# A two-layer cross-attention kernel: new order of work on every engine, new PSUM banks, some copies on another engine, and columns turned through a zero-step operand

**Profiler page.** The page is one execution under the profiler, slowest core; times in us unless marked ns, Lnnn a source line. Parts: engine busy times, 40 slices in busy tenths (PEclk is TensorE's granted clock), DMA queues, the critical chain, the costliest instruction groups (busy, mean ns, idle before and its releaser), DMA issues.

```text
span 69.5 us, 1405 instructions; the slowest of 8 cores (68.1 to 69.5 us)
## 1 busy us (share of the span) xinstructions
PE 63.7 (92%) x434; PEld 58.2 (84%) x434; DVE 49.4 (71%) x184; ACT 40.2 (58%) x128; POOL 30.9 (44%) x51
## 2 busy tenths in 40 slices
PE   4949999999999996999999999999999999999920
PEld 4939997889879984999899999999989898988800
DVE  0043786499999849636719999989988894987450
ACT  0733025883997999997998873026030684486200
POOL 5134033538388229969892350559985000000000
PEclk9999999999999999999999999999999999999999
DMA  0777999999989720000000000000000000002534
GB/s 0 192 162 245 308 304 318 311 297 307 286 300 308 302 80 5 0 0 0 0 9 0 0 0 0 0 0 5 0 0 9 0 5 0 0 0 100 202 137 165
DMA packets 3991, 7.57 MB, mean 109 GB/s; under 512 B 400, under 2 KB 1680, under 8 KB 3984
## 3 DMA queue, kind: packets, MB, share of 16 engines
q1 hardware_dynamic: 3552, 6.70, 30.5%
q10 hardware_dynamic: 432, 0.79, 3.7%
HBM read 6.44 MB, written 1.05 MB: 108 GB/s over the span
## 4 chain that ended last, share of the span: by engine, by line
PE 78%; ACT 6%; DMA 5%; DVE 5%; issue 1%; DVEq 0%
PE bank L665 26%; PE bank L808 6%; PE bank L658 6%; PE bank L660 6%; PE bank L659 5%; DMA first<-in_all 5%; PE bank L764 4%; PE bank L865 3%; PE bank L848 3%; PE bank L859 3%; PE bank L672 3%; PE bank L836 3%; PE bank L795 3%; PE bank L801 3%; DVE X L1207 2%; PE bank L778 2%
## 5 line engine op out<-in xcount | busy, mean ns | idle before, releaser
L665 PE MATMUL bank<-xT,A 128*128 128x256 f32 x32 | 7.7, 383 | 0.0
L665 PEld LDWEIGHTS bank<-xT,A 128*128 128x128 f32 x32 | 5.8, 190 | 0.9 <-issue 0.3
L672 PE MATMUL bank<-zeros 128*128 128x128 f32 x22 | 5.2, 424 | 1.0 <-POOL zeros L282 1.0
L310 POOL TENSOR_TENSOR rstd<-wide_var,nhalf 128x4 f32<-128x4 f32 x4 | 4.2, 1056 | 4.0 <-DVE wide_var L1086 3.9
L542 ACT ACTIVATE prob<-bank,nmax 128x128 f32<-128x128 f32 x16 | 5.7, 375 | 0.1
L672 PEld LDWEIGHTS bank<-zeros 128*128 128x128 f32 x22 | 4.9, 331 | 1.0 <-POOL zeros L282 1.0
L325 POOL TENSOR_TENSOR prob<-prob,ri 128x512 f32<-128x512 f32 x4 | 4.2, 1042 | 3.2 <-DVE ri L1142 3.2
L377 POOL TENSOR_TENSOR X<-O,bias_row 128x512 f32<-128x512 f32 x4 | 5.0, 1286 | 0.7 <-ACT bias_row L419 0.7
L419 ACT ACTIVATE xT<-bank 128x512 f32<-128x512 f32 x6 | 3.6, 597 | 2.7 <-PE bank L836 2.7
L306 POOL TENSOR_TENSOR rstd<-wide_var,nhalf 128x2 f32<-128x2 f32 x4 | 2.9, 727 | 4.5 <-DVE wide_var L1070 4.5
L1207 DVE SCALAR_TENSOR_TENSOR X<-bank,ri,X 128x256 f32<-128x256 f32 x8 | 3.7, 484 | 1.7 <-PE bank L865 1.6
(11 more groups left out here) (149 smaller groups left out, 192.9 us busy)
## 6 DMA issues: line engine op xcount, KB each, us to landing
YV<-in_all SPq DMA_DIRECT2D x4, 256.0 KB, 9.5
X<-in_all SPq DMA_DIRECT2D x3, 256.0 KB, 9.1
value_w<-in_all SPq DMA_DIRECT2D x2, 384.0 KB, 10.8
out<-X SPq DMA_DIRECT2D x3, 256.0 KB, 2.2
row<-in_all SPq DMA_DIRECT2D x1, 640.0 KB, 13.8
WqT<-in_all ACTq DMA_DIRECT2D x2, 257.0 KB, 7.2
turned<-in_all SPq DMA_DIRECT2D x1, 512.0 KB, 14.5
Y1T<-in_all SPq DMA_DIRECT2D x1, 512.0 KB, 16.1
```

Of the source, the lines that this page charges most:

```text
L310: pool.tensor_tensor(rstd[g][:, PER:STATS], wide_var[g][:, PER:STATS], nhalf[:], ALU.pow).then_inc(yv_rooted, 1)
L665: last = pe.matmul(dst, lhsT, rhs, start=(k == 0), stop=(k == len(terms) - 1))
L672: pe.matmul(unused, zeros[:], zeros[:], start=True, stop=True)
```

**Old kernel.**

- time, median of 3 runs: 71.86 us (71.68 to 72.05)
- profiled execution: span of the slowest core: 69.5 us (all cores 68.1 to 69.5)
- TensorE (PE) busy: 63.7 us, 92% of the span, 434 instructions
- VectorE (DVE) busy: 49.4 us, 71%
- ScalarE (ACT) busy: 40.2 us, 58%
- GpSimd (POOL) busy: 30.9 us, 44%
- share of PE in the chain that ended last: 78%
- granted TensorE clock: 1.00 on this core in every slice

**Computes.**

```python
def cma(x1, x2, ...):                       # once with x2 = ctx, once with x2 = fside
    x1n = ln(x1) * g1 + b1 ; x2n = ln(x2) * g2 + b2
    q, k, v = x1n @ Wq + bq, x2n @ Wk + bk, x2n @ Wv + bv
    attn = softmax(q @ k.T * 256 ** -0.5)
    return (attn @ v) @ Wo + bo

# layer 0
o = cma(x, ctx, ...) + cma(x, fside, ...) + x
x1 = (ln(o) * lng + lnb) @ fc_W + fc_b + o
# layer 1
Q, K, V = x1 @ Wq + bq, ctx @ Wk + bk, ctx @ Wv + bv
out = x1 + (softmax(Q @ K.T * 256 ** -0.5) @ V) @ Wo + bo
```

**Change tried.** The change does four things. The lists of steps of TensorE, ScalarE, VectorE and GpSimd get new orders, and the table of PSUM banks is new, with a bank of their own for the first layer's scores (`S_BANK`). Some steps go to another engine. To VectorE: `norm_probs` of groups 0 to 2, `norm_ctx` of 1 and 2, `norm_fside` of 0 and 1, `copy_yvT` of 2 and 3, `copy_t(3)`, `high_ctx(0)`, `high_o(3)`, `copy_prob1T(2)` and `make_C(1)`. To ScalarE: `make_C(0)`, `scale_A(1)`, `norm_fside` of 2 and 3, `copy_probT(0)`, `copy_x1T` of 1 and 3 and `copy_ctx1(0)`. The four repeating copies on GpSimd are gone: the transpose reads the column itself through an operand whose step along the 128 elements is zero. At the start TensorE multiplies zeros 8 times instead of 6, then turns `b1`, then multiplies zeros 3 times instead of 5, and only then forms the keys. The number of products and transposes is the same as before. Semaphores become one for each group where two engines now share a step.

The diff, cut to its core (the lists of ScalarE and VectorE to their first parts):

```diff
-B1_BANK, M_BANK, W1_BANK, C1_BANK, WR_BANK, MEAN_BANK, BIAS_BANK = 1, 2, 3, 3, 2, 0, 7
-K_BANK = (0, 3)
-A_BANK = (2, 6)
-AT_BANK = (5, 0)
-V_BANK = (7, 5)
+B1_BANK, M_BANK, W1_BANK, C1_BANK, WR_BANK, MEAN_BANK, BIAS_BANK = 0, 1, 0, 1, 7, 4, 2
+K_BANK = (1, 3)
+A_BANK = (2, 7)
+AT_BANK = (5, 2)
+V_BANK = (5, 3)
 W_BANK = (5, 6)
-XT_BANK = (4, 7, 0, 7)
-YVT_BANK = (6, 6, 0, 6)
-T_BANK = (3, 4, 2, 1)
-PT_BANK = (7, 4, 5, 1)
-CT_BANK = (0, 7, 6, 0)
-PROJ_BANK = (4, 5, 4, 5)
-OT_BANK = (7, 2, 0, 2)
-FC_BANK = ((1, 6), (4, 7), (5, 3), (1, 6))
-X1T_BANK = (0, 2, 0, 1)
-T1_BANK = (4, 7, 6, 0)
-S1_BANK = ((2, 5), (3, 4), (2, 1), (4, 6))
-P1T_BANK = (7, 3, 5, 0)
-C1T_BANK = (5, 0, 7, 4)
-PROJ1_BANK = ((7, 3), (2, 1), (6, 3), (5, 2))
+XT_BANK = (4, 6, 7, 4)
+YVT_BANK = (6, 6, 4, 5)
+T_BANK = (3, 4, 0, 6)
+S_BANK = (2, 1, 3, 1)
+PT_BANK = (2, 1, 4, 3)
+CT_BANK = (2, 5, 6, 2)
+PROJ_BANK = (3, 5, 4, 1)
+OT_BANK = (0, 7, 6, 7)
+X1T_BANK = (2, 1, 1, 6)
+T1_BANK = (3, 4, 4, 7)
+P1T_BANK = (5, 5, 3, 4)
+C1T_BANK = (1, 2, 2, 6)
+FC_BANK = ((3, 5), (0, 4), (5, 0), (3, 0))
+S1_BANK = ((2, 6), (7, 2), (3, 0), (6, 1))
+PROJ1_BANK = ((4, 5), (0, 7), (3, 1), (5, 0))
...
-    def repeat_b1():
-        pool.wait_ge(Wk_loaded[0], 16)
-        pool.tensor_copy(b1_rep[:], on_rows(col[:, B1:B1 + 2 * CQ], 2 * CQ)).then_inc(b1_repeated, 1)
...
-    def repeat_mean():
-        pool.wait_ge(mean_found, 1)
-        pool.tensor_copy(mean_rep[:], on_rows(mean_col[:], CQ)).then_inc(mean_repeated, 1)
-
-    def repeat_biases():
-        pool.wait_ge(bias_added, 1)
-        pool.tensor_copy(bias_rep[:], on_rows(bias_col[:, 2 * CQ:3 * CQ], CQ)).then_inc(bias_repeated, 1)
-
-    def repeat_key_bias():
-        pool.wait_ge(M_copied, 1)
-        pool.tensor_copy(wr_rep[:], Mf[:, :, DK:DK + 1].broadcast_to([128, CQ, 128])).then_inc(wr_repeated, 1)
...
     constants()
-    repeat_b1()
     root_x(0)
     root_x(1)
     root_yv(0)
     shift_yv(0)
     root_x(2)
-    repeat_key_bias()
     root_yv(1)
     shift_yv(1)
     root_yv(2)
-    root_x(3)
     shift_yv(2)
     root_yv(3)
+    sum_bo()
     shift_yv(3)
-    norm_probs(0)
-    sum_bo()
+    root_x(3)
+    low_W(0)
+    mul_bf()
+    scale_fc()
     mul_mean()
-    scale_fc()
-    norm_probs(1)
-    norm_probs(2)
     mul_b0()
-    low_W(0)
     norm_probs(3)
-    repeat_mean()
-    mul_bf()
+    bias_o(0)
     low_F()
-    repeat_biases()
     root_out(0)
-    root_out(1)
-    bias_o(0)
     bias_o(1)
     bias_o(2)
+    root_out(1)
+    root_out(2)
     bias_o(3)
-    root_out(2)
     root_out(3)
...
-    make_C(1)
+    make_C(0)
     copy_keys(0)
     copy_A(0)
     copy_keys(1)
     copy_xT(0)
-    copy_A(1)
     copy_xT(1)
     scale_A(0)
-    copy_M()
-    norm_fside(0)
+    copy_A(1)
+    scale_A(1)
     norm_ctx(0)
     copy_yvT(0)
+    copy_t(0)
+    copy_xT(2)
+    copy_M()
+    copy_t(1)
     copy_values(0)
-    norm_fside(1)
-    copy_xT(2)
-    norm_ctx(1)
-    copy_t(0)
-    copy_t(1)
     copy_yvT(1)
-    norm_ctx(2)
+    norm_fside(2)
+    copy_values(1)
+    exps(0)
+    exps(1)
+    norm_ctx(3)
+    high_W(0)
+    norm_fside(3)
+    high_W(1)
+    copy_probT(0)
     copy_xT(3)
-    exps(0)
-    norm_ctx(3)
-    copy_yvT(2)
-    copy_t(3)
-    exps(1)
-    copy_yvT(3)
     exps(2)
-    high_W(0)
-    copy_values(1)
-    high_ctx(0)
-    exps(3)
-    high_W(1)
+    acc_bf()
     average_F()
     copy_probT(2)
+    acc_b0()
+    copy_W1()
     high_ctx(1)
-    acc_b0()
...
     def turn_columns(dst, src, n, ready):
 
         for k in range(n):
-            last = pe.transpose(dst[:, 128 * k:128 * k + 128], src[:, k, :], ident[:])
+            last = pe.transpose(dst[:, 128 * k:128 * k + 128], src[:, k:k + 1].broadcast_to([128, 128]), ident[:])
         last.then_inc(ready, 1)
 
     def turn_b1():
         pe.wait_ge(idents_made, 2)
-        pe.wait_ge(b1_repeated, 1)
-        turn_columns(bank[B1_BANK], b1_rep, 2 * CQ, b1_turned)
+        pe.wait_ge(Wk_loaded[0], 16)
+        turn_columns(bank[B1_BANK], col[:, B1:B1 + 2 * CQ], 2 * CQ, b1_turned)
 
...
     def turn_key_bias():
         pe.wait_ge(idents_made, 2)
-        pe.wait_ge(wr_repeated, 1)
-        turn_columns(bank[WR_BANK], wr_rep, CQ, wr_turned)
+        pe.wait_ge(M_copied, 1)
+        turn_columns(bank[WR_BANK], Mf[:, :, DK], CQ, wr_turned)
 
     def turn_mean():
         pe.wait_ge(idents_made, 2)
-        pe.wait_ge(mean_repeated, 1)
-        turn_columns(bank[MEAN_BANK], mean_rep, CQ, F_averaged)
+        pe.wait_ge(mean_found, 1)
+        turn_columns(bank[MEAN_BANK], mean_col, CQ, F_averaged)
 
     def turn_biases():
         pe.wait_ge(idents_made, 2)
-        pe.wait_ge(bias_repeated, 1)
-        turn_columns(bank[BIAS_BANK], bias_rep, CQ, bias_turned)
+        pe.wait_ge(bias_summed, 2)
+        turn_columns(bank[BIAS_BANK], bias_col[:, 2 * CQ:3 * CQ], CQ, bias_turned)
...
     def scores(g):
 
         pe.wait_ge(tT_copied[g], 1)
-        pe.wait_ge(yvT_copied, g + 1)
+        pe.wait_ge(yvT_copied[g], 1)
         for j in range(4):
             at = slice(128 * j, 128 * j + 128)
-            last = pe.matmul(bank[T_BANK[g]][:, at], tT[g][:, at], yvT[g][:, at], start=True, stop=True)
+            last = pe.matmul(bank[S_BANK[g]][:, at], tT[g][:, at], yvT[g][:, at], start=True, stop=True)
         last.then_inc(s_ready, 1)
...
-    warm_clock(6, bank[7][:, 0:128])
+    warm_clock(8, bank[7][:, 0:128])
+    turn_b1()
+    warm_clock(3, bank[7][:, 0:128])
     keys(0)
-    turn_b1()
-    warm_clock(5, bank[7][:, 0:128])
     multiply_A(0)
     keys(1)
     turn_x(0)
     turn_A(0)
+    turn_x(1)
     multiply_A(1)
-    turn_x(1)
+    multiply_M()
     turn_A(1)
-    multiply_M()
     queries(0, 0)
+    queries(1, 0)
     queries(0, 1)
-    queries(1, 0)
     turn_yv(0)
     values(0)
+    turn_x(2)
     queries(1, 1)
-    turn_x(2)
-    multiply_W(0)
+    scores(0)
     queries(2, 0)
+    turn_yv(1)
+    values(1)
     queries(2, 1)
-    turn_yv(1)
-    scores(0)
-    turn_x(3)
+    turn_key_bias()
     scores(1)
     turn_yv(2)
+    multiply_W(0)
+    multiply_W(1)
+    scores(2)
+    multiply_W1()
+    turn_probs(0)
+    turn_x(3)
+    turn_yv(3)
+    turn_probs(1)
+    context(0)
+    pe.wait_ge(W_ready, 2)
     queries(3, 0)
     queries(3, 1)
-    turn_yv(3)
-    scores(2)
-    turn_probs(0)
-    pe.wait_ge(W_biased, 1)
-    values(1)
-    multiply_W1()
+    turn_probs(2)
+    context(1)
     scores(3)
-    context(0)
-    turn_probs(1)
-    multiply_W(1)
-    context(1)
-    turn_key_bias()
-    turn_probs(2)
     project(0)
+    context(2)
     turn_mean()
+    turn_biases()
+    turn_o(0)
+    project(1)
     turn_probs(3)
-    context(2)
-    project(1)
-    turn_o(0)
+    layer1_offsets()
     context(3)
+    project(2)
     turn_o(1)
-    project(2)
     fc(0, 0)
+    turn_o(2)
     fc(0, 1)
+    fc(1, 0)
     project(3)
-    turn_biases()
-    pe.wait_ge(W1_ready, 1)
-    layer1_offsets()
-    turn_o(2)
-    turn_o(3)
-    fc(1, 0)
-    pe.wait_ge(bias_ready, 1)
-    fc(1, 1)
-    fc(2, 0)
-    fc(2, 1)
     turn_x1(0, 0)
     turn_x1(0, 1)
+    fc(1, 1)
+    turn_o(3)
+    queries1(0)
+    fc(2, 0)
     turn_x1(1, 0)
     turn_x1(1, 1)
-    fc(3, 0)
-    fc(3, 1)
-    queries1(0)
-    queries1(1)
-    turn_x1(2, 0)
-    turn_x1(2, 1)
     scores1(0, 0)
     scores1(0, 1)
+    fc(2, 1)
+    queries1(1)
+    fc(3, 0)
+    turn_x1(2, 0)
     scores1(1, 0)
+    turn_probs1(0, 0)
+    turn_x1(2, 1)
     scores1(1, 1)
+    fc(3, 1)
+    turn_probs1(0, 1)
+    queries1(2)
     turn_x1(3, 0)
     turn_x1(3, 1)
-    queries1(2)
-    turn_probs1(0, 0)
-    turn_probs1(0, 1)
+    context1(0)
+    scores1(2, 0)
+    turn_probs1(1, 0)
+    scores1(2, 1)
+    turn_probs1(1, 1)
     queries1(3)
-    scores1(2, 0)
-    context1(0)
-    turn_probs1(1, 0)
-    turn_probs1(1, 1)
-    scores1(2, 1)
+    project1(0, 0)
+    context1(1)
     scores1(3, 0)
     scores1(3, 1)
-    project1(0, 0)
-    context1(1)
+    project1(0, 1)
     turn_probs1(2, 0)
     turn_probs1(2, 1)
-    project1(0, 1)
     project1(1, 0)
     project1(1, 1)
     turn_probs1(3, 0)
     turn_probs1(3, 1)
-    pe.wait_ge(final_added, 1)
     context1(2)
     context1(3)
     project1(2, 0)
+    project1(2, 1)
     pe.wait_ge(final_added, 2)
-    project1(2, 1)
     project1(3, 0)
     pe.wait_ge(final_added, 3)
     project1(3, 1)
...
+    def norm_ctx(g):
+
+        dve.wait_ge(yv_shifted, g + 1)
+        for b in range(PER):
+            j = 2 * b
+            last = dve.tensor_scalar(yvn[g][:, b, 0, :], YV[g][:, b, 0, :], rstd[g][:, PER + j:PER + j + 1],
+                                     shift[g][:, j:j + 1], ALU.mult, ALU.add)
+        last.then_inc(ctx_normed[g], 1)
+
+    def copy_yvT(g):
+        dve.wait_ge(yvT_ready, g + 1)
+        copy(yvT[g][:], bank[YVT_BANK[g]][:], yvT_copied[g])
+
+    def norm_probs(g):
+        dve.wait_ge(sum_inverted, g + 1)
```

(200 more changed lines are left out.)

58 lines of the change are left out of this document (24 added, 34 removed).

**Forecast.** The prediction took TensorE to bound the kernel. It summed 0.7 us at the start plus 0.5 in holes minus 0.3 for new waits to 0.9 us less, giving 71.0 us, range 70.0 to 72.3.

**Outcome.** Run time went up by 3.1%.

The kernel after takes 74.93 us (73.50 to 75.43, 6 runs) where the kernel before takes 71.83 us (71.68 to 72.15): a ratio of 1.031 (1.025 to 1.037). Every ratio compares undisturbed runs alone, here three of the six (73.50, 74.53 and 74.57 us), and so need not equal the quotient of the two medians. Measured a second time, together with two variants, it took 73.09 us against 72.07 us, a ratio of 1.015 (1.008 to 1.021). The two differ mostly by the clock: in five of the first six runs one or two cores had a mean granted TensorE clock of 0.970 to 0.977 and spans up to 73.1 us, with the other cores at 0.991 or more and 69 to 71 us; the run without such a core took 73.50 us. The second time it was one core in one of four runs.

The account below looks back on a forecast made before the run.

Parts of the forecast that it names:

- The start: Start of the kernel: closing TensorE's 0.92 us pause lets fast passes begin earlier; 0.7 us counted of a possible 0.95.
- The fear that TensorE would fall back: After the early keys: TensorE waits for copied keys and query weights, falling back to 0.205 us a pass.
- The holes between 26 and 32 us: TensorE's loosest stretch: 0.5 us recovered from a 0.54 us hole and smaller ones of some 0.3.
- New waits at copies that moved: Copies moved to other engines: new waits there cost perhaps 0.3 us.
- the 0.54 us hole: TensorE's hole in 26 to 32 us; with smaller ones of some 0.3, counted as 0.5 us recovered.
- The way to the other side: At the start some twenty passes cost 0.1 us more each, plus new VectorE waits: 72.9 us; chance of slower 0.20.
- GpSimd's copies and the zero-step operand: The four repeating copies that go were on GpSimd, said to be off the chain; no gain counted for them.

**Why the prediction was wrong.**

The prediction was 71.0 us: 0.7 us gained at the start, 0.5 in TensorE's holes, 0.3 lost to new waits. The kernel took 74.93 us against 71.83 (in a second measurement 73.09 against 72.07).

The main cause of the measured outcome: the new orders make VectorE stand still behind GpSimd at two places, at the first because GpSimd waits for a late load, and that opens two holes in TensorE's work. Measured on one chip, the kernel before takes 72.07 us, the new start alone takes 0.97 off (71.10), all the other new orders, banks and copies, with both places mended (group 3's variance and root ahead of GpSimd's wait for the load, GpSimd's last roots ahead of its additions), leave it there (71.23, not told apart from 71.10 by the noise), and the two places as they are add 1.86 (73.09). Where a core also loses its clock, some 1.7 us more came on top in the one trace that caught it; in five of the six runs that gave 74.93, one or two cores had such a lowered clock.

**The start: the size came near by luck.** The claim was that closing TensorE's 0.92 us pause makes the fast passes begin earlier, so that the first input rows are turned earlier, worth 0.7 us. Put into the kernel before alone, the new start gave 0.97 us (71.10 against 72.07). But the claim was read off the slowest core. Over the eight cores of the kernel before the fast passes began between 4.8 and 9.7 us, with the new start between 5.4 and 6.9; the first rows were turned at 8.39 to 10.09 us before and at 9.20 to 9.84 with the new start, on the average 0.14 later. So the late cores came forward and the early ones fell back: over all timed runs the mean span of a core fell by 0.3 us, that of the slowest, which is the metric, by 1.0. The fear that TensorE would fall back while it waits for the query weights did not come true in the trace of the kernel after: it waited 1.26 and 1.01 us for two loads and the passes behind them took 0.11 us.

**The holes between 26 and 32 us: wrong, and the first step that failed.** The claim was that 0.5 us of holes would close "as VectorE takes the probabilities and the new order feeds TensorE sooner". It was argued from the busy shares, not from what the lists wait for. GpSimd's list now has the sum of the bias rows ahead of the shift and root of group 3, and those rows land at 24.78 us. GpSimd waited 1.20 us for them, its root of group 3 then stood beside a product of VectorE (1.23 us instead of 0.71), the normalisation of group 3 on VectorE began at 27.23 us, beside GpSimd's next products, and TensorE was busy 4.11 us of 6 instead of 5.46. With the sum of two other rows, already there, in place of the late ones, the kernel took 71.58 us, against 71.83 for the kernel before.

**New waits at copies that moved, 0.3 us: mis-sized, and of another kind.** The two places cost 1.86 us together, six times as much, and neither is a copy that waits. VectorE's pair of instructions that normalises group 3 took 2.22 us instead of 0.73, and two additions on 2 elements a partition took 0.97 and 1.27 us instead of 0.17; each ended within 0.15 us of the GpSimd instruction that ran beside it. That the load of VectorE (6.3 us more) sets the pace is ruled out: with both places mended VectorE is still 3.3 us busier than before, and the kernel takes 71.23 us. One more wait, which keeps GpSimd's next instruction off until the normalisation is done, brought the pair to 0.74 us (0.72 to 0.74 on all eight cores, where five had 2.22) and the kernel to 72.43 us. GpSimd's last steps in another order brought the additions to 0.17 us and the kernel to 72.61 us. The Trainium skill, page "SBUF — State Buffer", section "SBUF: two separate sides", states that the port pair shared by VectorE and GpSimd is an exclusive lock: between a GpSimd instruction and one of VectorE that runs in a two-port mode or has two inputs in SBUF, the first to start holds the pair for its whole length and the other fully blocks. The traces agree where VectorE's 0.17 us instructions ended only with a 1.28 us addition of GpSimd; in which mode a VectorE instruction runs, they do not show. They differ for GpSimd's roots: beside those (0.7 to 1.1 us) an instruction of the normalisation took its usual 0.41 us, so a root does not hold VectorE for its whole length.

The sign was already in the trace of the kernel before. The pair that normalises the second input of group 3 took 1.30 us there, beside a product of GpSimd, and 0.59 for group 2, and the 0.54 us hole which the prediction counted as a reserve ended with it:

```profile
22.06 0.59 DVE L1101 TENSOR_SCALAR yvn<-YV,rstd,shift 128x128 f32<-128x128 f32 x2
25.53 1.30 DVE L1101 TENSOR_SCALAR yvn<-YV,rstd,shift 128x128 f32<-128x128 f32 x2
25.69 1.05 POOL L325 TENSOR_TENSOR prob<-prob,ri 128x512 f32<-128x512 f32 x1 [2.44 <-DVE ri L1142]
26.97 0.63 PE L778 MATMUL bank<-ident,yvn 128*128 128x128 f32 x4 [0.54 <-DVE yvn L1101]
```

**The way to the other side: named, but tied to the wrong place.** The prediction gave 72.9 us for a clock that falls back at the start. In the one trace that caught such a core it fell back behind a 2.04 us hole at 26.4 to 28.4 us, and twenty passes then took 4.05 us instead of 2.39. There the granted clock read 0.62 from 28 to 30 us and 0.53 from 30 to 32:

```profile
28.00:30.00 2.00, 1.56 (x8) 1.59 (x9) 1.97 (x5) 0.46 (x1) 2.00 (x4) 0.62 0.00 0
30.00:32.00 2.00, 2.00 (x12) 2.00 (x11) 1.56 (x4) 2.00 (x12) 2.00 (x2) 0.53 0.00 0
```

The Trainium skill, page "TensorE: Matmul & The Clock Gate", section "What's actually happening", states an idle level of 1.2 GHz and a busy level of 2.4 GHz. The trace agrees in the ratio: passes of 0.21 us behind the hole, 0.11 ahead of it.

**GpSimd's copies and the zero-step operand:** the prediction said that the copies are off the chain. In the trace of the kernel before TensorE waited for none of them, so this held as far as the trace goes. Turning a column through the zero-step operand takes as long as before (272 ns for a transpose, either way).

What stays open: what brings the clock down on some cores and in some runs only. With only the second stall mended, the trace had a hole of 2.26 us at the same place and its core kept a clock of 1.00. With group 3 early, where no core of the trace had that hole, one core still showed 0.976 in one of ten runs. The kernel before showed none under 0.991 in the 35 runs measured beside the variants. Nor is it settled how the 1.86 us divide: mended one at a time, group 3 early gave a ratio of 1.000 and the additions 1.009, against 1.015 for the kernel after and 0.989 for both, and the single ones were measured on another chip than the rest. The late rows are in that sum too: with them and without the first standstill the ratio was 1.008, with neither 0.997.

**What to carry to other kernels.**

When VectorE and GpSimd get new orders, lay their lists side by side in time: some SBUF-to-SBUF instructions of one stand still until a long one of the other ends, so a 0.17 us step can cost 1.27, and a wait that keeps them apart can free the critical step. In a list with a fixed order, look for the step that waits for the latest load and ask what stands behind it. A hole in TensorE's work can be dearer than it is long, since the clock may fall behind it. Where the slowest of eight cores counts, read a forecast from all of them: a change that mostly makes the cores alike gave 0.97 us here, though the mean core gained 0.3.

**What the runs showed of the hardware.**

- The standstill goes both ways: GpSimd's root of two elements took 1.23 us beside VectorE's product of the probabilities (25.95 to 26.63 us) and 0.71 us on core 0, where the root started 0.15 us ahead of that product.
- A VectorE instruction on 2 elements a partition is held as well as a long one: 0.97 and 1.27 us against 0.17.
- Not every VectorE instruction is held. Beside GpSimd's 1.28 us addition the pair that gathers the statistics took its usual 0.24 us, and beside its 1.30 us subtraction (42.88 to 44.18 us) an instruction that reads PSUM (43.26) took its usual 0.68.
- At the start passes took 0.205 us while the granted clock read 1.00, so there the pass time tells more than the row of the clock: passes of that length had a granted clock of 0.53 to 0.62 later on.
